# A five-stage transformer block on one core: where the gate and up weights are rounded, how the down weights travel, and how context rows are weighed

## The chip, the cores and the metric

The kernel runs on one core of a Trainium2 chip. TensorE (PE; its weight loads are listed as PEld), VectorE (DVE), ScalarE (ACT) and GpSimd (POOL) run their own instruction streams and meet at semaphores; SyncE (SP) issues nearly all DMA transfers. The metric is device microseconds (us) of one execution of the whole program. The outputs must be those of the reference.

## What is computed

The inputs are x (32 batches, 100 rows, 512 columns), a context of 361 rows of 512 columns for each batch, and the weights. Cut to its core:

```
# L0, first half: decay scan over the context, mean over time; added to x, layernorm
s_t = sigmoid(decay) * s_(t-1) + (ctx_t @ W_in.T + b_in);  summary = mean_t(s_t @ W_out.T + b_out)
x1  = x + tanh(g0) * (layernorm(x + summary) * gamma + beta)
# L0, second half: mixture of 16 experts, 2 for each row, and a shared feed-forward
x2  = x1 + tanh(g) * (sum of 2 chosen experts (inner width 352) + shared (inner width 704))
# L1, first half: attention of 100 rows over 361 context rows and the 100 rows themselves
x3  = x2 + tanh(g) * softmax(q @ [ctx; -k].T / sqrt(512)) @ [ctx; v] @ wo.T     (as the kernel arranges it)
# L1, second half: block-scaled 8 bit feed-forward, inner width 2048
def _mx_dequant(t):      # blocks of 32 along the last axis
    scales = max(max_abs(block) / 448, 1e-30)
    return float8_e4m3(block / scales) * scales
g, u = (_mx_dequant(h) @ _mx_dequant(w).T for w in (gate_w, up_w))     # both (2048, 512)
out  = x3 + tanh(g_ffn) * (_mx_dequant(silu(g) * u) @ _mx_dequant(down_w).T)
```

The scan and the mean are linear, so the summary is a weighted sum over the 361 context rows, taken ahead of the two 512x512 matrices. The rounded weights of the last half depend on nothing but the inputs: they can be made at any time before the last stage.

## The kernel before, in words

`program` runs five stages one after the other. Each is a block of its own: all engines meet before the next one starts. Products of the main stages are made in bf16 with a high and a low part of each operand (HI and LO), three matmuls for each product (PAIRS). The eight PSUM banks are shared by all stages.

**Stage 1, `summary_phase`** (0 to 162 us of the profiled execution). It has 16 rounds, `part(t, k)`. In a round SP loads one 128-row tile of the gate weights and one of the up weights into `wstage` (L226, L227) and the context rows of two batches into `crow` (L233, L235). PE weighs those two batches (L396): 3 float32 matmuls for each batch, with the stationary operand `wcol` of 4 columns, of which one is not zero, so that four batches collect in 4 rows of bank 0. DVE finds the block scales of both weight tiles (`mx_scales`, L93 to L97) and rounds (`mx_round`, L104 to L111); POOL subtracts and multiplies back (L263, L266); PE turns both tiles (L404, 8 transposes); ACT writes the high part into `gateT` and `upT` (L293), DVE the low part (L338). Every second round ACT takes the four weighed rows out (L290), PE turns them (L385) and ACT keeps them (L279). Behind the rounds come the products with the two matrices (L437), one after the other, and the summary. In a trace each of these float32 matmuls of L396 and L437 has two records. SP's loads of round t wait for `round_done` of round t-2 ahead of the context rows, so weights and context go at one pace.

**Stage 2, `route_phase`** (162 to 622 us): rows, routing, shared feed-forward. The change leaves its code alone.

**Stage 3, `expert_phase`** (622 to 873 us): 16 rounds, one for each expert, with one 128x512 piece of the down weights of the last stage beside: DVE rounds it (`mx_piece`), POOL scales it (L1141), PE turns it (L1305), ACT and DVE write `downT` in SBUF (`mx_hi` L1164, `mx_low` L1221). `downT` stays in SBUF until the last stage.

**Stage 4, `attention_phase`** (873 to 1459 us): 8 groups (t) of 4 batches (i), in one software pipeline. For batch b, PE runs `attend(b-1)` (L1824), `score(b)` (L1838), `output(b-1)` (L1851), `turn_prob(b)` (L1862), `turn_rows(b+4)` (L1780), `new_values(b+1)` (L1806), and at the end of a group `project(t+1)` (L1794, 96 matmuls in 8 pieces q, banks 4 and 5 in turn). The keys of a batch reach PE turned: ACT and POOL split the context rows into `V` (L1617, L1559), and SP transposes `V` by DMA into the single buffer `KT` (`turn_keys`, L1482), which waits until `score(b)` has read the batch before. SP's order in a batch is: `send_x2` (L1460), `turn_keys(b+1)`, `load_ctx(b+3)` (L1471, L1473), send `x3` (L1523), `load_pick` (L1451), `load_xin` (L1454), wait until `x3` has landed, load `xres` (L1536). DVE's order is: `attended_lo` (L1706), `nmax` (L1744, L1747), `new_values_lo`, `norm`, `inverse`, low part of `pT` (L1754), `rows_lo` (L1688), `add` (L1719), `gathered` (L1668), `moments` (L1674), and at the end of a group `project_lo` (L1696, 8 times).

**Stage 5, `mx_phase`** (1459 us to the end): 25 row tiles through gate and up (L2131) and down (L2143).

## Time and profile before

| what | value |
|---|---|
| median of 3 runs | 2279.53 us (2279.42 to 2279.7) |
| the profiled execution, whole time | 2274.15 us |
| its span in the trace | 2272.4 us |
| PE busy | 1986.0 us, 87% |
| DVE busy | 1451.4 us, 64% |
| POOL busy | 798.3 us, 35% |
| ACT busy | 574.6 us, 25% |
| main DMA queue, share of 16 engines' span | 43.9% |
| HBM read, written | 166.68 MB, 62.70 MB |

All rows come from the one profiled execution. Since all engines meet between the stages, the time is a sum over five stages, and each stage has its own bound: the shares over the whole span hide that. So the views are read by stage: busy time by window, then in each stage the waits, and the instructions in order of time. A row's "idle before" says how long the engine had nothing to do ahead of an instruction and what released it. A busy PE is not PE at its peak, because ends of matmuls are modelled and overlap.

### The profile page before, as it was taken

Reading aid. Unit: us, or ns where it says so; the run is one execution under the profiler, and the core shown is the slowest. Engines: PE = TensorE matmul, PEld = TensorE weight load, DVE = VectorE, ACT = ScalarE, POOL = GpSimd, SP = SyncE. Lnnn points to the kernel's source line nnn. Section 1 sums busy time; section 2 is a strip of 40 time slices with the busy share of each in tenths; the row PEclk is TensorE's granted clock in tenths of the full one; section 3 lists DMA queues with packets and bytes.
Section 4 is the critical chain, followed back from the end, with each engine's and each line's share of the span. In section 5 each row is a group of like instructions: output and inputs, shape, how many; then the busy total and the mean of one; then the engine's idle time right before and its main releaser. Section 6 shows DMA issues by size and latency. Waiting matters only on the chain. (4 is left out here: it accounts for less than half of the span.)

```text
span 2272.4 us, 35937 instructions
## 1 busy us (share of the span) xinstructions
PE 1986.0 (87%) x12303; PEld 1122.4 (49%) x12303; DVE 1451.4 (64%) x2430; ACT 574.6 (25%) x1085; POOL 798.3 (35%) x632
## 2 busy tenths in 40 slices
PE   6872799899889993898898898599999999999998
PEld 1221445645467772566566666444444444444443
DVE  8967666774268884444454454367777777777774
ACT  1112122212156662332232332211111111111110
POOL 4545443343022334333343432123333333333332
PEclk9985899999989997899999999899999999999999
DMA  8737341322178874566878676313332333332322
GB/s 279 241 118 247 93 140 60 108 72 71 34 250 258 257 248 118 135 145 156 184 157 158 162 159 133 99 38 71 68 72 61 69 69 69 66 71 58 73 60 51
DMA packets 363337, 282.85 MB, mean 124 GB/s; under 512 B 249767, under 2 KB 274343, under 8 KB 363249
## 3 DMA queue, kind: packets, MB, share of 16 engines
q1 hardware_dynamic: 353104, 260.12, 43.9%
q0 software_dynamic: 10144, 21.53, 3.5%
q8 instruction: 59, 0.97, 0.2%
q14 instruction: 30, 0.24, 0.0%
HBM read 166.68 MB, written 62.70 MB: 101 GB/s over the span
## 5 line engine op out<-in xcount | busy, mean ns | idle before, releaser
L2131 PE MATMUL bank<-gateT,xqT 128*128 128x512 bf16 x1200 | 277.6, 381 | 24.2 <-DMA xqT<-mxb 20.3
L2131 PE MATMUL bank<-upT,xqT 128*128 128x512 bf16 x1200 | 275.3, 379 | 0.0
L2143 PE MATMUL bank<-downT,mhT 128*128 128x512 bf16 x1200 | 269.1, 381 | 6.6 <-DMA mhT<-hb 6.6
L2131 PEld LDWEIGHTS bank<-gateT,xqT 128*128 128x128 bf16 x1200 | 117.6, 98 | 168.4 <-DMA xqT<-mxb 20.8
L2012 POOL TENSOR_TENSOR hq<-hr,hscale 128x1024 f32<-128x1024 f32 x50 | 95.6, 1911 | 293.1 <-DVE hr L2093 293.1
L2143 PEld LDWEIGHTS bank<-downT,mhT 128*128 128x128 bf16 x1200 | 117.9, 98 | 150.0 <-DMA mhT<-hb 7.1
L2131 PEld LDWEIGHTS bank<-upT,xqT 128*128 128x128 bf16 x1200 | 117.4, 98 | 141.7 <-issue 0.2
L1559 POOL TENSOR_TENSOR V<-arow,V 128x512 bf16<-128x512 f32 (+1 forms) x96 | 108.2, 1156 | 157.9 <-ACT V L1617 157.9
L2083 DVE TENSOR_TENSOR hraw<-mact,bank 128x512 f32<-128x512 f32 x100 | 68.2, 682 | 129.7 <-ACT mact L2046 129.7
L2046 ACT ACTIVATE mact<-bank 128x512 f32<-128x512 f32 x100 | 59.3, 593 | 324.4 <-PE bank L2131 324.3
L1794 PE MATMUL bank<-xgT,wT 128*128 128x400 bf16 x768 | 133.3, 336 | 2.5 <-DVE xgT L1688 1.3
L1330 PE MATMUL bank<-xsT,gu 128*128 128x256 bf16 (+1 forms) x1152 | 130.7, 275 | 0.9 <-DVE xsT L1254 0.8
L2015 POOL TENSOR_TENSOR hb<-hq,hb 128x1024 bf16<-128x1024 f32 x50 | 106.5, 2130 | 64.9 <-ACT hb L2042 64.9
L1330 PEld LDWEIGHTS bank<-xsT,gu 128*128 128x128 bf16 (+1 forms) x1152 | 117.0, 107 | 17.0 <-issue 6.2
L942 PE MATMUL bank<-xT,gs 128*128 128x384 bf16 (+3 forms) x720 | 113.9, 310 | 9.8 <-DVE hs L770 8.7
L1838 PE MATMUL bank<-KT,qT 128*100 128x361 bf16 x384 | 79.4, 367 | 44.3 <-DMA KT<-V 44.2
L942 PE MATMUL bank<-xT,us 128*128 128x384 bf16 (+3 forms) x720 | 110.3, 304 | 0.0
L958 PE MATMUL bank<-ds_,hsT 128*128 128x512 bf16 (+1 forms) x450 | 106.8, 390 | 0.0
L1794 PEld LDWEIGHTS bank<-xgT,wT 128*128 128x128 bf16 x768 | 75.6, 99 | 59.5 <-issue 2.2
L396 PE MATMUL bank<-crow,wcol 128*4 128x512 f32 (+1 forms) x192 | 92.9, 636 | 11.5 <-DVE wcol L332 11.5
L2042 ACT ACTIVATE hb<-hq 128x1024 bf16<-128x1024 f32 x50 | 52.8, 1055 | 182.0 <-POOL hq L2012 182.0
L942 PEld LDWEIGHTS bank<-xT,gs 128*128 128x128 bf16 (+1 forms) x720 | 71.3, 102 | 47.9 <-issue 15.0
(253 smaller groups left out, 3501.0 us busy)
## 6 DMA issues: line engine op xcount, KB each, us to landing
crow<-in_ctx SPq DMA_DIRECT2D x32, 512.0 KB, 4.8
arow<-in_ctx SPq DMA_DIRECT2D x32, 512.0 KB, 4.3
gu_raw<-in_L_ffn_w_gate SPq DMA_DIRECT2D x16, 704.0 KB
gu_raw<-in_L_ffn_w_up SPq DMA_DIRECT2D x16, 704.0 KB
slots_d<-zeros SPq DMA_DIRECT2D x4, 2048.0 KB
xs<-slots_d SPq DMA_DIRECT2D x16, 512.0 KB
down_raw<-in_L_ffn_w_down SPq DMA_DIRECT2D x16, 512.0 KB, 4.5
eout_d<-eo SPq DMA_DIRECT2D x32, 256.0 KB, 2.1
```

Source lines behind the costliest of these rows:

```text
L396: ins = pe.matmul(bank[0][0:4, :], wcol[0:rows, r, m, :], crow[m][0:rows, r, :], start=m == 0 and r == 0, stop=m == 3 and r == 2)
L942: ins = pe.matmul(bank[2 * (q % 2) + v][0:rows_, 0:tn * P].rearrange("r (t q) -> r t q", q=P), w_[:, w, c, i0:i0 + rows_], xT[:, t0:t0 + t ...
L958: ins = pe.matmul(bank[4 + j % 3][:, :], hT[0:rows_, a, c, j * P:(j + 1) * P], ds_[0:rows_, w, c, :], start=n == 0, stop=n == 17)
L1330: ins = pe.matmul(bank[(k + m) % 2][0:rows, u * CAP:(u + 1) * CAP], gu[k][:, w, u, c, i0:i0 + rows], xsT[k][:, a, c, :], start=n == 0, sto ...
L1559: pool.tensor_tensor(V[k][0:rows, r, LO, :], crow[k][0:rows, r, :], V[k][0:rows, r, HI, :], ALU.subtract).then_inc(v_lo, 1)
L1794: ins = pe.matmul(bank[4 + q % 2][:, 0:NB * S], wT[:, h, c, w, (q % DC) * P:(q % DC + 1) * P], xgT[u][:, a, c, :], start=n == 0, stop=n == 11)
L1838: ins = pe.matmul(bank[0][0:S, at:at + n_], qT[:, a, c, i * S:(i + 1) * S], rhs, start=n == 0, stop=n == 11)
L2012: pool.tensor_tensor(blocks(hq[j][:, :]), blocks(hr[:, :]), wide(hscale[:, :], MXB), ALU.mult).then_inc(hdq_done, 1)
L2015: pool.tensor_tensor(hb[j][:, LO, :], hq[j][:, :], hb[j][:, HI, :], ALU.subtract).then_inc(hq_lo, 1)
L2083: dve.tensor_tensor(hraw[:, v * D:(v + 1) * D], act_g[v][:, :], bank[2 + v][:, :], ALU.mult).then_inc(h_done, 1)
L2131: ins = pe.matmul(bank[2 * u + v][:, :], xqT[k][:, a, c, :], w[:, h, c, i0:i0 + D], start=n == 0, stop=n == 11)
L2143: ins = pe.matmul(bank[6 + k][:, :].rearrange("p (r q) -> p r q", r=4), hT[j][:, a, c, :], downT[:, h, 2 * j + c // 4:16:4, c % 4, :], sta ...
```

## The change

Three things are done, with what they need in buffers and semaphores.

1. **Gate and up weights.** `summary_phase` no longer loads or rounds them. `attention_phase` does: 32 tiles of 128x512, four in each group (2 gate, 2 up). SP loads tile (t+1, i) at the head of batch i of group t. DVE's seven steps are spread over the batches and, `beside(t, q)`, over the 8 pieces of `project_lo`; POOL subtracts and scales (`scale_tile`); PE turns a tile behind `score` into bank 4 or 5 (`turn_tile`); ACT and DVE write the high and low parts (`tile_hi`, `tile_lo`). The first two pieces of `project` wait until `tile_lo` has read these banks.
2. **Down weights.** `expert_phase` writes a turned piece into one of two buffers `dnT` and SP sends it to DRAM (`down_d`, 256 KB each, 16 of them), at the end of a round. `mx_phase` loads all of it (2 MB high, 2 MB low) in its first tile, ahead of the first `down`.
3. **Context rows.** `summary_phase` takes four batches at once, 8 rounds, written out. `wcol` has 32 columns, of which the first is not zero. Batch j of the four goes to partitions 32j to 32j+31 of a bank: four column strips of PE, each with its own accumulation, in the order r outer, j inner. There are 8 row buffers instead of 4, and loads wait for the weighing two rounds before.

```diff
@@ summary_phase, SP
+                for t in range(FOURS):                     # FOURS = B // 4
+                    if t >= 2:
+                        sp.wait_ge(row_mm, t - 1)
+                    for j in range(4):
+                        m = t % 2 * 4 + j
+                        sp.dma_start(crow[m][:, 0:2, :], ctx[4 * t + j, 0:256, :].rearrange("(c p) d -> p c d", p=P)
+                                     ).then_inc(row_a[m], 16)
+                        sp.dma_start(crow[m][0:LAST, 2, :], ctx[4 * t + j, 256:CTX, :]).then_inc(row_a[m], 16)
...
@@ summary_phase, PE
+                def weigh(t):
+                    for j in range(4):
+                        pe.wait_ge(row_a[t % 2 * 4 + j], 32 * (t // 2) + 32)
+                    if t >= 2:
+                        pe.wait_ge(four_out, t - 1)
+                    for r, (_, rows) in enumerate(CT):
+                        for j in range(4):
+                            ins = pe.matmul(bank[t % 2][32 * j:32 * j + 32, :], wcol[0:rows, r, :],
+                                            crow[t % 2 * 4 + j][0:rows, r, :], start=r == 0, stop=r == 2)
+                    ins.then_inc(row_mm, 1)
+                for t in range(FOURS):
+                    weigh(t)
+                    if t >= 1:
+                        turn_four(t - 1)
+                    if t == 4:
+                        squares()
+                turn_four(FOURS - 1)
@@ expert_phase, SP, at the end of part(t, k)
+                    if later(t, 1):
+                        send_mx(t - 1, 1 - k)
...
+                def send_mx(t, k):
+                    sp.wait_ge(wT_hi, t + 1)
+                    sp.wait_ge(wT_lo, t + 1)
+                    sp.dma_start(down_d[:, :, bass.ds(t, 1), :].rearrange("p h a n -> p h (a n)"),
+                                 dnT[k][:, :, :, :].rearrange("p h c i -> p h (c i)")).then_inc(dnT_out[k], 16)
@@ attention_phase, SP
+                def load_tile(t, n):
+                    src, _, at = tile_of(t, n)
+                    if beyond(t, 1):
+                        sp.wait_ge(w_left, t * TILES - TILES + n + 1)
+                        apart(sp)
+                    sp.dma_start(wsrc[n][:, :], src[bass.ds(at * P, P), :]).then_inc(w_in[n], 16)
                 send_x2(NB, 0)
+                for n in range(TILES):
+                    load_tile(0, n)
                 def part(t, _):
                     for i in range(NB):
                         b, k = t * NB + i, i % 2
+                        if not last_of(t, GR):
+                            load_tile(t + 1, i)
                         if beyond(b, 1) and inside(b + AHEAD - 1, B):
                             send_x2(b + AHEAD - 1, k)
@@ attention_phase, POOL
+                def scale_tile(t, n):
+                    s = t * TILES + n
+                    pool.wait_ge(w_round, s + 1)
+                    pool.tensor_tensor(wq_[n][:, :], wq_[n][:, :], wsrc[n][:, :], ALU.subtract).then_inc(w_left, 1)
+                    pool.wait_ge(w_left, s + 1)
+                    apart(pool)
+                    pool.tensor_tensor(blocks(wq_[n][:, :]), blocks(wq_[n][:, :]), wide(wscale[n][:, :], MXB),
+                                       ALU.mult).then_inc(w_dq, 1)
...
+                for n in range(3):
+                    scale_tile(0, n)
...
+                        if i == 2:
+                            scale_tile(t, 3)
+                        if i == 3 and not last_of(t, GR):
+                            for n in range(3):
+                                scale_tile(t + 1, n)
@@ attention_phase, ACT and DVE, behind rows_hi and rows_lo
+                        tile_hi(t, i)
...
+                        tile_lo(t, i)
@@ attention_phase, DVE
                         dve.tensor_tensor(w[:, LO, q % DC, :], bank[4 + q % 2][:, 0:NB * S],
                                           w[:, HI, q % DC, :], ALU.subtract).then_inc(qk_lo, 1)
+                        beside(t, q)
+                def beside(t, q):
+                    if q in (0, 3):
+                        tile_blocks(t, q // 3)
+                    if q in (1, 4):
+                        tile_divided(q // 3)
+                        tile_step(q // 3)
+                    if q in (2, 5):
+                        tile_rounded(q // 3)
+                    if q == 5:
+                        tile_blocks(t, 2)
+                    if q == 6:
+                        tile_divided(2)
+                    if q == 7:
+                        tile_step(2)
+                        tile_rounded(2)
...
+                        if i == 0:
+                            tile_blocks(t, 3)
+                        if i == 1:
+                            tile_divided(3)
+                            tile_step(3)
+                        if i == 2:
+                            tile_rounded(3)
@@ attention_phase, PE
+                        if q < 2 and later(t, 1):
+                            pe.wait_ge(w_lo, t * TILES - 1 + q)
...
                         score(b, i)
+                        turn_tile(t, i)
                         if beyond(b, 1):
                             output(b - 1)
...
+                def turn_tile(t, n):
+                    s = t * TILES + n
+                    pe.wait_ge(w_dq, s + 1)
+                    if beyond(t, 1) or n >= 2:
+                        pe.wait_ge(w_lo, s - 1)
+                    for c in range(DC):
+                        ins = pe.transpose(bank[4 + n % 2][:, c * P:(c + 1) * P], wq_[n][:, c * P:(c + 1) * P],
+                                           ident[:, :])
+                    ins.then_inc(w_ps, 1)
@@ mx_phase, SP: load_down(HI) behind turn_rows(0, 0), load_down(LO) behind turn_rows(1, 1)
+                def load_down(h):
+                    sp.dma_start(downT[:, h, :, :, :].rearrange("p a c i -> p (a c i)"),
+                                 down_d[:, h, :, :].rearrange("p a n -> p (a n)")).then_inc(downT_in, 16)
@@ mx_phase, PE, down()
+                    if isinstance(t, int) and t == 0 and j == 0:
+                        pe.wait_ge(downT_in, 32)
```

`tile_blocks` is `mx_scales` on one tile (L93, L95, L97), `tile_divided` the multiplication of L104, `tile_step` the two operations of L106 and L109, `tile_rounded` the addition of L111.

## Rows read from the trace of the kernel before

**Rows 1.** The page, busy tenths in 40 slices of 56.8 us: PE.

```profile
PE   6872799899889993898898898599999999999998
```

**Rows 2.** By window: length, busy us of PE to POOL, clock, DMA share, GB/s.

```profile
0.00:162.00 162.00, 125.11 (x404) 39.35 (x404) 139.39 (x167) 28.83 (x60) 71.22 (x42) 0.95 0.68 212
...
622.00:872.00 250.00, 224.18 (x1824) 173.06 (x1824) 190.67 (x304) 150.90 (x240) 70.45 (x48) 0.97 0.76 239
...
876.00:1459.00 583.00, 490.56 (x4096) 341.75 (x4096) 260.31 (x544) 169.72 (x385) 206.25 (x224) 0.92 0.68 151
```

**Rows 3.** SP's own waits in stage 1: us in total, times, longest.

```profile
SPq L226 <- DVE wr L111: 52.3, 14, 5.0
```

**Rows 4.** Groups of stage 1: count | busy us, mean ns | idle before.

```profile
L104 DVE TENSOR_TENSOR wr<-wstage,inv 128x1024 f32<-128x1024 f32 x16 | 40.3, 2519 | 0.6
...
L111 DVE TENSOR_TENSOR wr<-wr,wm 128x1024 f32<-128x1024 f32 x16 | 19.6, 1226 | 0.5
```

**Rows 5.** Busy us by window, 20 to 40 us, columns as in Rows 2.

```profile
20.00:40.00 20.00, 16.49 (x54) 5.29 (x55) 19.52 (x21) 3.98 (x8) 10.04 (x5) 0.91 1.04 337
```

**Rows 6.** In order of time, stage 1: start us, us, engine, line.

```profile
4.08 0.43 SPq L233 DMA_DIRECT2D crow<-in_ctx  x1
...
142.20 5.32 PE L396 MATMUL bank<-crow,wcol 128*4 128x512 f32 x12
...
149.45 3.59 PE L437 MATMUL bank<-WT,sumT 128*32 128x512 f32 x8 [0.57 <-ACT sumT L279]
...
162.24 0.33 SPq L563 DMA_DIRECT2D gw<-in_L_ffn_gate_w  x1
```

**Rows 7.** In order of time, attention: scores [idle before <- releaser].

```profile
1211.25 3.07 PE L1838 MATMUL bank<-KT,qT 128*100 128x361 bf16 x12
...
1223.99 2.04 PE L1838 MATMUL bank<-KT,qT 128*100 128x361 bf16 x12 [1.08 <-DMA KT<-V]
...
1237.93 3.40 PE L1838 MATMUL bank<-KT,qT 128*100 128x361 bf16 x12 [3.30 <-DMA KT<-V]
...
1278.46 2.00 PE L1838 MATMUL bank<-KT,qT 128*100 128x361 bf16 x12
...
1421.41 2.01 PE L1838 MATMUL bank<-KT,qT 128*100 128x361 bf16 x12
...
1431.51 2.01 PE L1838 MATMUL bank<-KT,qT 128*100 128x361 bf16 x12
```

**Rows 8.** SP's own waits in attention, 940 to 1400 us.

```profile
SPq L54 <- DMA x_d<-xres: 99.7, 27, 6.5
```

**Rows 9.** In order of time: end of an expert round; start of attention.

```profile
853.90 2.30 SPq L1125 DMA_DIRECT2D eout_d<-eo  x2
...
854.89 0.68 DVE L1221 TENSOR_TENSOR downT<-bank,downT 128x512 bf16<-128x512 f32 x1
...
873.62 1.56 SPq L1451 DMA_DIRECT2D apick<-pick_d  x4
```

**Rows 10.** In order of time: the same steps as added, elsewhere in the kernel.

```profile
869.88 0.63 PE L1305 MATMUL bank<-ident,edq 128*128 128x128 f32 x4
...
1464.56 0.69 DVE L93 TENSOR_REDUCE xamax<-mxn 128x16 f32<-128x512 f32 x1
...
1468.15 0.69 DVE L2079 TENSOR_TENSOR mxr<-mxr,mxm 128x512 f32<-128x512 f32 x1
...
1468.92 1.05 POOL L2002 TENSOR_TENSOR mxq<-mxr,xscale 128x512 f32<-128x512 f32 x1 [4.98 <-DVE mxr L2079]
...
1470.70 1.15 POOL L2007 TENSOR_TENSOR mxb<-mxq,mxb 128x512 bf16<-128x512 f32 x1 [0.74 <-ACT mxb L2036]
```

**Rows 11.** In order of time, attention: DVE in a projection and behind a score.

```profile
1194.82 0.57 DVE L1696 TENSOR_TENSOR qT<-bank,qT 128x400 bf16<-128x400 f32 x1 [1.46 <-ACT qT L1605]
...
1226.63 0.64 DVE L1744 TENSOR_REDUCE anmax<-bank 100x1 f32<-100x461 f32 x1 [2.58 <-PE bank L1838]
```

**Rows 12.** In order of time, last stage: the first product with the down weights.

```profile
1510.65 5.34 PE L2143 MATMUL bank<-downT,mhT 128*128 128x512 bf16 x24
```

More of the change, by code:

```diff
@@ L174, in sem @@
             return nc.alloc_semaphore(f"summary_{name}")
-        crow = [sb(f"crow{k}", [P, 3, D]) for k in range(4)]
+        crow = [sb(f"crow{k}", [P, 3, D]) for k in range(8)]
         wrow = sb("wrow", [P, CTX])
@@ L300, in part @@
                                            ).then_inc(sq_ev, 1)
-                repeat(act, Steps(act, None), 16, part, unroll=2, tail=2)
-                keep_four(16)
+                keep_four(FOURS - 1)
                 act.wait_ge(fin_ps, 2)
@@ L377, in turn_four @@
                 def turn_four(t):
-                    pe.wait_ge(four_out, t)
-                    if later(t, 3):
-                        pe.wait_ge(four_kept, t - 2)
-                    apart(pe)
+                    pe.wait_ge(four_out, t + 1)
+                    if t >= 2:
+                        pe.wait_ge(four_kept, t - 1)
                     for c in range(DC):
-                        ins = pe.transpose(bank[3][:, c * 4:c * 4 + 4], four[:, c * P:(c + 1) * P],
-                                           ident[0:4, 0:4])
@@ L387, in turn_four @@
-                    ins.then_inc(four_ps, 2)
-                def part(t, k):
-                    if k == 0 and later(t, 2):
-                        turn_four(t)
-                    for i in range(2):
-                        pe.wait_ge(row_a[2 * k + i], t * 16 + (32 if k == 0 else 16))
-                        m = 2 * k + i
-                        for r, (_, rows) in enumerate(CT):
-                            ins = pe.matmul(bank[0][0:4, :], wcol[0:rows, r, m, :], crow[m][0:rows, r, :],
-                                            start=m == 0 and r == 0, stop=m == 3 and r == 2)
-                        ins.then_inc(row_mm, 1)
-                    pe.wait_ge(dq_done, t + 1)
-                    for n in range(2):
-                        if later(t, 1):
-                            pe.wait_ge(wT_lo, 2 * t - 1 + n)
-                        for c in range(DC):
-                            ins = pe.transpose(bank[1 + n][:, c * P:(c + 1) * P], dq[k][:, n, c * P:(c + 1) * P],
-                                               ident[:, :])
-                        ins.then_inc(wT_ps, 1)
-                    if isinstance(t, int) and t == 14:
-                        squares()
+                        ins = pe.transpose(bank[2 + t % 2][:, c * P:(c + 1) * P], four[t % 2][:, c * P:(c + 1) * P],
+                                           ident[:, :])
@@ L420, in squares @@
                             ins.then_inc(sq_ps, 1)
-                repeat(pe, Steps(pe, None), 16, part, unroll=2, tail=2)
-                turn_four(16)
+                for t in range(FOURS):
+                    weigh(t)
+                    if t >= 1:
+                        turn_four(t - 1)
+                    if t == 4:
+                        squares()
+                turn_four(FOURS - 1)
                 pe.wait_ge(sq_ev, 8)
@@ L1050, in expert_phase @@
         wamax, winv = sb("eamax", [P, D // MXB]), sb("einv", [P, D // MXB])
+        dnT = [sb(f"dnT{k}", [P, 2, DC, P], BF16) for k in range(2)]
+        dnT_out = [sem(f"dnT_out{k}") for k in range(2)]
         wst_in = sem("wst_in")
@@ L1209, in part @@
                         split_down(t + 1)
-                repeat(act, Steps(act, None), E, part, unroll=2, tail=2)
-                mx_hi(E - 1)
+                repeat(act, Steps(act, None), E, part, unroll=2, head=4, tail=2)
+                mx_hi(E - 1, 1)
                 squares_hi(E - 1)
```

206 lines of the change are left out of this document (96 added, 110 removed).

## The prediction, made before the changed kernel was run

> **What bounds the kernel now.** I read the page's slices first: PE is at 6 to 8 tenths in the first three slices, which are stage 1, at 2 in the fourth, and at 8 to 9 in most of the later ones [rows 1]. All engines meet between stages, so the window view came next, by stage [rows 2]. In stage 1 (0 to 162) DVE is busy 139.4 of 162 us, in the expert stage PE 224.2 of 250, in attention PE 490.6 of 583. So one pace per stage: DVE rounding weights, then PE, then PE with something else in 92 us of idle time. What ends last in each stage I read from waits and from rows in order of time.
>
> Stage 1: SP stands 52.3 us in all until DVE has rounded a tile, ahead of the context loads [rows 3]. Two DVE additions or multiplications of the same 128x1024 size take 2519 and 1226 ns [rows 4]; the longer one runs while POOL scales. Rounding sets the pace; the loads could go faster, for a window of this stage moved 337 GB/s at a DMA share of 1.04, against 212 GB/s over the stage [rows 2, 5].
>
> Attention: the scores of a group of four start at 1211.25, 1223.99, 1237.93 and one step later, the next group at 1278.46: 67.2 us. Two of the four steps end in a wait for the transposed keys, 1.08 and 3.30 us here [rows 7], and so it is in most groups; the step with the projection does not wait. In the last group, where loads have run out, a step takes 10.10 us [rows 7]: PE's own length. SP waits 99.7 us in 27 batches, 3.7 us each, for x3 to land before it can go on to the next transposes [rows 8]. So two of four steps are paced by SP's order and the DMA queues, two by PE.
>
> **The change part by part.** Stage 1, loads. Context is 32x361x512x4 = 23.66 MB, the two squares 2.10 MB: 25.76 MB, at 337 GB/s 76.4 us. Context loads start near 4 us now [rows 6]; the five small ones ahead shrink to three, but data take time to land, so I keep 4. With 310 GB/s it is 83 us. I take 80: loads end at 84. Weights (8.39 MB) and DVE's rounding leave the stage, and nothing else of DVE is in the loop.
>
> Stage 1, PE. 12 records, two batches, take 5.32 us [rows 6]: 0.443 us each, 24 for four batches. Bounds for a round of four: 10.64 us if the strips do not run abreast, 2.66 if all four do. Loading four batches takes 2.96 MB / 337 GB/s = 8.8 us. Below 8.8 loads set the pace, above it PE. No row shows strips of this kind; 6.1 of the 8.0 us between the bounds lie below 8.8, so I take loads as the pace and half the long bound, 5.3 us, behind the last load: 89. From the end of weighing (147.52) to the first product with a square is 1.93 us, from there to the next stage 12.79 [rows 6]; both stay, 104. One us more for PE at its lower clock behind short bursts (the 8 records of 3.59 us would be 7.2 at half clock, the upper end): 105 instead of 162.2. **-57**, bounds -52 and -60.
>
> By the Trainium skill, "TensorE: Matmul & The Clock Gate", Part 3: Packing small matmuls, outputs in distinct 32-column strips run concurrently, and three of them measured 2.38x. By that a round would take 10.64/2.38 = 4.5 us or less, an estimate from that page, and the first rival below would be less likely; no run here shows it yet.
>
> Expert stage. Each of 16 rounds sends 256 KB more, 0.8 us at 337 GB/s beside a DMA share of 0.76 [rows 2]. SP leaves its two result transfers at 856.2, DVE has written the low part by 855.6 [rows 9], so SP's new wait costs nothing; its issue delays the next round's weight load by some 0.45 us. PE has cover in most rounds. I take +3, bounds 0 and 12 (0.8 us in 15 rounds). The last piece goes out only after its low part and must land before attention starts at 873.62 [rows 9]; two or three issues of 0.43 and a landing: +2.
>
> Attention, per tile. PE: four float32 transposes, 0.63 us with their tail [rows 10]; I take 0.6. DVE: the seven steps from L93 to L111 take 3.59 us, and the low part 0.68 [rows 9, 10]: 4.27, 137 us for 32 tiles. POOL: 1.05 and 1.15 us [rows 10], 70 us in all. DVE is busy 260 of 583 us now, POOL 206 [rows 2], so both fit by volume. By place: in a projection piece DVE idles 1.46 us before its 0.57 us [rows 11], 2.03 in all, and PE looks at it one piece later; the longest inserted parcel is 1.8 us (addition, then scales of the next tile). That fits with the slack of the double bank. Behind a score DVE idles 2.58 us [rows 11] and gets 0.68 plus at most 1.6 per batch. So DVE is covered; if the cover goes, each uncovered us per tile costs 32. POOL's values(b+1) wait at most behind one scaling at the end of a group, in the step where keys have slack. SP waits for POOL's subtraction of the tile before; that one runs in the batch before, and nothing of SP's is late by it.
>
> Attention, per step. PE-paced steps: 0.6 us each, two per group. Key-paced steps: PE's 0.6 hides in the wait, but SP issues one more load (0.43 us as in [rows 6]) ahead of send_x2 and of the transposes, and 256 KB take 0.8 us of queues. Bounds 0 (the load lands while SP waits for x3) and 1.25; I take 1.0, since these steps run at SP's pace [rows 7, 8]. Seven groups: 7 x (1.2 + 2.0) = 22.4, last group 4 x 0.6 = 2.4: **+25**, bounds 11 and 28.
>
> Start of attention: the first four tiles are loaded late on SP, and the first projection's pieces wait behind them on DVE; behind that the first scaling stands in front of values(1) on POOL and so of the second batch's keys. Bounds 2 and 10, **+6**. This is DVE's longest new wait: behind it are `qk_lo` of all pieces, and PE waits for these.
>
> Last stage: 4.2 MB of down weights, 12.5 us of loads, are issued in the first tile, each half behind the transposes that matter; the first use is at 1510.65, 50 us into the stage [rows 2, 12]. 0, upper bound 4.
>
> Sum: 2274.15 - 57 + 3 + 2 + 25 + 6 = 2253.2 for the profiled execution, -21. The median before is 5.4 above that execution; the same -21 on 2279.5 gives **2258.5**.
>
> **The rivals.** (B) The strips do not run abreast: the change doesn't do what its third part says. Stage 1 is then PE's: first four loaded at 13, 8 rounds of 10.64, turning 8 x 0.6, squares (32 transposes) 8 x 0.6, tail 14.7: 122 to 123, -39 instead of -57. Total -3: **2276.5**. For it: two records per float32 matmul, all in order on one engine. Against it: 10.64 must not shrink even by a fifth.
>
> (C) The key-paced steps take nothing: the load lands in SP's wait of 3.7 us. -14 more in seven groups, -4 at the start, -5 in the expert stage and its end: -44, **2235.5**. For it: that wait [rows 8]. Against it: the load is issued behind the wait, not in it.
>
> (D) DVE and POOL stand in each other's way. A DVE operation with two inputs took 2519 instead of 1226 ns beside POOL [rows 4]. If each of POOL's two new operations holds DVE up for its length on the path, 2.20 us per tile, that is 70 us: +49 in all, **2328.5**, slower. It decides from 0.66 us per tile (21/32). For it: DVE has two chains that PE waits for, low parts and maxima. Against it: 2.58 us of idle per batch behind a score, and the waits for keys, have to be used up first [rows 7, 11].
>
> The Trainium skill, "SBUF — State Buffer", section Who interferes with whom, says that a DVE instruction with two SBUF inputs and a GpSimd instruction that reads SBUF block each other for a whole instruction. By that page (D)'s mechanism exists and only its place is open; the pair of durations in stage 1 agrees with it.
>
> **How the numbers follow.** Forecast 0.60, B 0.15, C 0.15, D 0.10. The forecast's own range, from its terms' bounds, is 2241 to 2277. 0.2% of the time, 4.6 us, is about what can be told from no change. Faster by more: 0.57 + 0.05 of B + all of C = 0.77; within: 0.02 + 0.06 of B = 0.08; slower: 0.01 + 0.04 of B + 0.10 of D = 0.15. The range takes in C, the forecast, B and the lower part between B and D: 2235 to 2289.
>
> **What would show it.** The first transfer of the routing stage at 105 (123 under B), with DMA near a share of 1 in stage 1. Starts of two batches' records of L396's successor less than 0.2 us apart if strips run abreast, 0.44 if not. Attention longer by 31 (about 13 under C, 100 under D); groups of 70.4 us instead of 67.2; waits for keys no shorter. In the projections DVE's idle time before each low part mostly gone, PE's still near 0; if PE waits there for DVE, D is at work. The expert stage within 5 us. The prediction is wrong if loads in stage 1 stay near 250 GB/s without DVE's brake (84 becomes 107), or if DVE's parcels reach PE's chain.

## The result, and the profile after

The changed kernel takes 2260.59 us (median of 4 runs, 2259.18 to 2262.31) against 2279.48 us for the kernel before beside it (4 runs): a ratio of 0.9921, 95% interval 0.9904 to 0.9939. The forecast was 2258.5 us. Five more rounds, later, gave 2254.49 against 2271.05 us, ratio 0.9925 (0.9903 to 0.9947).

By stage, from each stage's first transfer to the next one's, in us. "Again" is the profiled execution of the same program in those later rounds:

| stage | before | after | again | change | forecast |
|---|---|---|---|---|---|
| 1, summaries | 162.2 | 107.5 | 107.3 | -55 | -57 |
| 2, routing | 459.5 | 457.5 | 457.5 | -2 | 0 |
| 3, experts | 251.9 | 258.2 | 256.6 | +5 to +6 | +5 |
| 4, attention | 585.7 | 625.3 | 614.4 | +29 to +40 | +31 |
| 5, last | 813.0 | 812.1 | 813.6 | -1 to +1 | 0 |

The page of the changed kernel, busy time by engine and the slices of PE and of its clock:

```profile
span 2260.6 us, 35814 instructions
...
PE 1927.7 (85%) x12227; PEld 1119.5 (50%) x12303; DVE 1466.8 (65%) x2539; ACT 575.1 (25%) x1085; POOL 812.1 (36%) x664
...
PE   3527998988799846789988889599999999999998
...
PEclk8758999999899977989999999899999999999999
```

PE has fewer busy slices at the start than in [rows 1]: stage 1 is two slices long, not three. The routing stage, which the change leaves alone, took 457.5 to 461.7 us in the profiles of all runs here, so its -2 shows nothing.

The windows of stages 1, 3 and 4 (length; busy us of PE, PEld, DVE, ACT, POOL; clock; DMA share; GB/s), which answer to [rows 2]:

```profile
0.00:107.00 107.00, 53.37 (x276) 17.85 (x276) 10.09 (x20) 11.93 (x28) 3.11 (x10) 0.82 0.79 242
...
565.00:823.00 258.00, 220.31 (x1808) 172.86 (x1824) 191.96 (x304) 152.21 (x240) 70.47 (x48) 0.97 0.78 249
823.00:1448.50 625.50, 513.95 (x4224) 360.83 (x4224) 405.71 (x800) 185.55 (x417) 289.50 (x292) 0.91 0.67 154
```

In stage 1 DVE falls from 139.4 to 10.1 us. In attention it does 145 us more, POOL 83, and PE 23. A window inside stage 1 and what PE waits for there:

```profile
20.00:80.00 60.00, 30.45 (x184) 11.79 (x184) 0.47 (x1) 8.40 (x19) 0.00 (x0) 0.76 1.04 321
```

```profile
PE bank L325 <- DMA crow<-in_ctx: 48.3, 8, 14.9
```

The loads run at a share of 1.04 and 321 GB/s, and all eight rounds of weighing wait for them. The last round and what follows, in order of time (start, us, engine, line):

```profile
87.63 0.23 PEld L325 LDWEIGHTS bank<-crow,wcol 128*32 128x32 f32 x8 [4.04 <-issue]
87.66 5.14 PE L325 MATMUL bank<-crow,wcol 128*32 128x512 f32 x24 [3.83 <-DMA crow<-in_ctx]
88.49 0.22 PEld L325 LDWEIGHTS bank<-crow,wcol 128*32 128x32 f32 x4 [0.63 <-issue]
89.34 0.22 PEld L325 LDWEIGHTS bank<-crow,wcol 128*32 128x32 f32 x4 [0.63 <-issue]
...
92.73 1.44 PE L336 MATMUL bank<-ident,four 128*128 128x128 f32 x8
```

The 24 records go in six slots of 0.855 us, four weight loads in each: four strips at a time, at the lower clock (0.85 is twice the 0.43 of a record of 512 columns at the full one). The mean granted clock is 0.76 of full over 20 to 80 us, where PE is busy 30.45 of 60 us; in the run with one strip, below, it is 0.98 over 20 to 100 us, where PE is busy 77.5 of 80. The sixth of the eight rounds ran at the full clock and took 2.78 us, the others 4.46 to 5.35.

Attention, SP's own waits from 876 to 1436 us, which answer to [rows 8]:

```profile
SPq L54 <- DMA x_d<-xres: 117.2, 30, 7.0
SPq L54 <- PE bank L1892: 97.1, 11, 16.0
SPq L54 <- POOL V L1535: 18.1, 10, 2.5
SPq L54 <- POOL awq L1553: 14.0, 7, 9.5
```

The last two are new: SP waits for values and for a weight tile from POOL. The start of one group, POOL first, then SP, then PE's scores of the second context:

```profile
1114.08 1.27 POOL L1553 TENSOR_TENSOR awq<-awq,awsrc 128x512 f32<-128x512 f32 x1 [2.84 <-DVE awq L1708]
1115.50 1.05 POOL L1556 TENSOR_TENSOR awq<-awq,awscale 128x512 f32<-128x512 f32 x1
1116.50 3.57 POOL L1535 TENSOR_TENSOR V<-arow,V 128x512 bf16<-128x512 f32 x3
```

```profile
1117.73 4.08 SPq L1454 DMA_TRANSPOSE KT<-V  x3
```

```profile
1125.81 1.52 PE L1892 MATMUL bank<-KT,qT 128*100 128x361 bf16 x7 [2.03 <-DMA KT<-V]
```

POOL scales the third weight tile of the new group ahead of the values of its second context; keys and scores come late by it. Before the change, these transposes start 2.9 us after the scores of the first context, on the average of seven groups; here they start 4.7 us after them. The mean length of each step from scores to scores, over seven groups:

| step | before | after | again | forecast change |
|---|---|---|---|---|
| 1st to 2nd context | 11.13 | 12.82 | 12.67 | +0.6 |
| 2nd to 3rd | 14.81 | 16.25 | 14.75 | +1.0 |
| 3rd to 4th | 14.07 | 14.13 | 14.51 | +1.0 |
| 4th to next group | 27.79 | 28.66 | 28.66 | +0.6 |
| seven groups | 474.7 | 503.0 | 494.2 | +22.4 |

In the kernel before, the steps to the third and to the fourth context wait for keys in most groups; these the forecast took as paced by keys, the other two as paced by PE. The columns "after" and "again" are a warning: one program's seven groups differ by 9 us between two executions, nearly all in the step to the third context (19.9 and 12.8 us in the first group alone). A difference of that size in one profile shows nothing; the step to the second context, in contrast, is 12.65 to 12.84 us in all four profiles of this attention stage (these two and the two of the experiments on stage 1).

### The profile page after: what moved, and what is told of

It is laid out like the page before. It is cut to its first block and busy times, and to the rows that moved or that the text cites. A ratio compares the mean times of both kernels' runs of the same rounds, so it can differ in the third digit from the quotient of the medians.

```text
span 2260.6 us, 35814 instructions
## 1 busy us (share of the span) xinstructions
PE 1927.7 (85%) x12227; PEld 1119.5 (50%) x12303; DVE 1466.8 (65%) x2539; ACT 575.1 (25%) x1085; POOL 812.1 (36%) x664
## 5 line engine op out<-in xcount | busy, mean ns | idle before, releaser
L2203 PE MATMUL bank<-gateT,xqT 128*128 128x512 bf16 x1150 | 266.4, 381 | 28.1 <-DMA xqT<-mxb 21.9
L1892 PE MATMUL bank<-KT,qT 128*100 128x361 bf16 x384 | 80.9, 372 | 51.9 <-DMA KT<-V 51.8
L894 PE MATMUL bank<-ds_,hsT 128*128 128x512 bf16 (+1 forms) x440 | 102.1, 382 | 1.3 <-issue 0.4
L636 ACT ACTIVATE sg<-bank 128x384 f32<-128x384 f32 (+3 forms) x60 | 26.2, 437 | 265.8 <-PE bank L878 265.8
```

The source lines that it names most:

```text
L894: ins = pe.matmul(bank[4 + j % 3][:, :], hT[0:rows_, a, c, j * P:(j + 1) * P], ds_[0:rows_, w, c, :], start=n == 0, stop=n == 17)
L1892: ins = pe.matmul(bank[0][0:S, at:at + n_], qT[:, a, c, i * S:(i + 1) * S], rhs, start=n == 0, stop=n == 11)
L2203: ins = pe.matmul(bank[2 * u + v][:, :], xqT[k][:, a, c, :], w[:, h, c, i0:i0 + D], start=n == 0, stop=n == 11)
```

## Experiments

All are edits of the changed kernel unless said; the diffs are cut to the lines that matter. Each ratio is to the kernel before, with its 95% interval; the changed kernel's own is 0.9925 (0.9903 to 0.9947), so two variants can be told apart from about 0.35%, 8 us. The kernel before took 2271.05, 2268.66 and 2273.59 us beside the three groups of runs, so variants of different groups are compared by their ratios, at 22.5 us to 1%.

**The changed kernel again.**

> The changed kernel once more, beside the three that follow, so that they have it on the same chip. Both theories expect 2255 to 2262 us, 17 to 23 us under the kernel before.

2254.49 us, ratio 0.9925, 16.6 us under the kernel before: the level lies just below the range, the difference just short of it.

**One strip instead of four.** `wcol` is [128, 3, 4, 4] again with the weights on its diagonal:

```diff
-  pe.matmul(bank[t % 2][32 * j:32 * j + 32, :], wcol[0:rows, r, :], crow[...],
-            start=r == 0, stop=r == 2)
+  pe.matmul(bank[t % 2][0:4, :], wcol[0:rows, r, j, :], crow[...],
+            start=r == 0 and j == 0, stop=r == 2 and j == 3)
```

> The first stage of the changed kernel, but its weighing goes through one strip of four columns, as in the kernel before, and not through four strips. Theory (the four strips run abreast, and only so are the loads the bound of the first stage): a round of 24 records takes 24 times 0.43 to 0.44 us, that is 10.5 us, in place of 5, eight rounds 84 us, so PE ends them some 14 us later; the routing stage starts at 119 to 124 us in place of 107.45, and the time is 2272 to 2278 us. Rival (the loads end the stage in either form, so the strips buy nothing and only the rounding that left the stage does): routing starts at 106 to 109 us, time as that of the changed kernel within 2 us.

2275.47 us, ratio 1.0021 (1.0003 to 1.0039); routing starts at 128.3 us. The last round here, and PE's waits in the stage:

```profile
101.87 12.04 PE L326 MATMUL bank<-crow,wcol 128*4 128x512 f32 x24 [2.18 <-DMA crow<-in_ctx]
```

```profile
PE bank L326 <- DMA crow<-in_ctx: 19.2, 4, 14.9
```

12.04 us against 5.14, and PE waits for loads in four rounds, no longer in eight. The whole gain of the change hangs on the strips: without them, stage 1 gains 34 us and the rest gives them back. The stage came out 4 us longer than the theory's upper end. Four of the eight rounds took the expected 10.46 us, the first two 23.18 together, the third 12.16 and the last 12.04 (granted clock 0.93 over 90 to 115 us), and between the rounds PE spends another 9.8 us on turns and waits.

**Context loads of rounds 3 to 8 cut to 16 rows.**

```diff
-  sp.dma_start(crow[m][:, 0:2, :], ctx[4 * t + j, 0:256, :]...)
+  h = P if t < 2 else 16
+  sp.dma_start(crow[m][0:h, 0:2, :], ctx[4 * t + j, 0:256, :]...[0:h])
```

> The first stage of the changed kernel with the context loads of rounds 3 to 8 cut to 16 rows each; the weighing then works on stale rows, so the summaries are wrong. Theory (loads of 20 MB at 315 to 330 GB/s bound the first stage): it ends at 60 to 75 us in place of 107, the weighing rounds following one another at 4.5 to 5.4 us. Rival (the weighing, eight rounds at the low clock with their turns, is the bound already or lies close behind): 95 us or more.

The rows left out make the summaries wrong. 2229.31 us, a single run; the stage ends at 82.09, 25 us earlier, between the theory's range and the rival's. So the loads were the bound of the changed kernel, but the range was too low: I left out the 17 us from the start of the last round to the end of the stage, and the wait for two full rounds of loads at the start. Its last round:

```profile
64.65 2.78 PE L328 MATMUL bank<-crow,wcol 128*32 128x512 f32 x24 [2.51 <-DMA crow<-in_ctx]
```

The same 24 records at the full clock: 2.78 us, near the 2.66 that the prediction gave as lower bound for four strips abreast.

**The third scaling behind the norm of the first context.**

```diff
+  if i == 0:
+      scale_tile(t, 2)
   if i == 3 and not last_of(t, GR):
-      for n in range(3):
+      for n in range(2):
           scale_tile(t + 1, n)
```

> The changed kernel, with GpSimd's subtraction and scaling of a group's third weight tile moved from the end of the group before to the first context of the group, behind its values and its norm. Theory (the third scaling stands ahead of the values of the second context on GpSimd's queue and makes the step from the first to the second context of each group bound by the keys): the wait of the scores for KT at the second context (2.0 us in 7 groups) goes below 0.5, that step goes back from 12.8 to 11.1 to 11.7 us, and the time falls by 7 to 12 us, to 2249 to 2254. Rival (the keys of that context are late by their own loads and the queue of SyncE, or what the step gives comes back in the next, where the keys are always late): the time stays within 2 us of the changed kernel's.

2247.72 us, ratio 0.9894 (0.9870 to 0.9918): 7 us by the medians, less than can be told apart. The transposes for the second context start 2.8 us after the scores again, and that step fell to 11.38 us as expected: the third scaling's place was its cause. But the next step rose to 16.47, and seven groups took 494.3. POOL now scaled ahead of the values for the third context; whether that is why the next step rose isn't shown, and the run with the scalings behind the values, below, speaks against it.

**Weight tiles loaded at the start of the stage.**

```diff
   load_ctx(0, 0)
+  for n in range(TILES):
+      load_tile(0, n)
...
   send_x2(NB, 0)
-  for n in range(TILES):
-      load_tile(0, n)
```

> The changed kernel, with the first four weight tiles of the attention stage loaded at its start, behind the first context, and not after the first four rows. Theory (VectorE stands 5.3 us at the first tile's load in front of the second low part of the projections, and TensorE 3.8 us behind it): both waits go, attention starts its first scores 3.5 to 5 us earlier, the time falls by 3 to 5 us to 2256. Rival (a megabyte of loads at the start delays the gathered rows and the first context by as much, 1 MB at 330 GB/s being 3.2 us): within 1.5 us of the changed kernel.

2251.02 us, ratio 0.9910 (0.9888 to 0.9931), not told apart. In the trace the wait of PE for the low part (4.42 us in the repeat) is gone, and the first scores come 66.9 us into the stage instead of 69.5; the other 1.8 us went elsewhere. The second picks, now issued behind these loads, go out 23.9 us into the stage instead of 20.1, and PE's waits for the first rows grew by 3.2 us.

**Weight tiles loaded behind the transposes.**

```diff
-  load_tile(t + 1, i)
   send_x2(...)
   turn_keys(b + 1, 1 - k)
+  load_tile(t + 1, i)
```

> The changed kernel, with each weight tile's load of the attention stage given by SyncE behind the three transposes of the next keys, and no longer ahead of them. Theory (the issue of that load and its wait, 0.66 us on SyncE's queue, stand ahead of the transposes in the steps that the keys pace: transposes begin 7.18 and 5.78 us after the scores before them, in place of 6.52 and 4.96 in the kernel before): both figures go back to 6.4 to 6.6 and 4.9 to 5.2, and the time falls by 5 to 10 us, two steps of seven groups by 0.66 at least. Rival (the transposes' start is set by the arrival of the row that SyncE waits for, and the keys by the transfer, so the issue is hidden): the time stays within 2 us of the changed kernel's.

2250.49 us, ratio 0.9931 (0.9909 to 0.9953); seven groups 495.6 us. Over groups two to seven, the transposes of the third context did start earlier (6.46 us after the scores before, not 7.18), those of the fourth did not (5.93, not 5.78), and the time didn't move: the theory falls, the issue of these loads costs nothing that can be seen here.

**Scalings directly behind the values.**

```diff
   values(b + 1, 1 - k)
+  if i in (0, 2):
+      scale_tile(t, 2 + i // 2)
   fetch(...); norm(...)
-  if i == 2:
-      scale_tile(t, 3)
   if i == 3 and not last_of(t, GR):
-      for n in range(3):
+      for n in range(2):
           scale_tile(t + 1, n)
```

VectorE divides the fourth tile one step earlier and rounds it one step earlier.

> The changed kernel, with the third and the fourth scaling of a group on GpSimd put directly behind the values of the first and the third context, ahead of GpSimd's gathers and its norm; VectorE rounds the fourth tile one step earlier for it. In the run with only the third scaling moved behind the norm, the step to the second context fell from 12.7 to 11.4 us, but it then stood ahead of the values of the next, and that step rose from 14.8 to 16.5. Theory (GpSimd's values have to find it idle at every step): both steps keep their gain, 11.2 to 11.7 and 14.5 to 15.2 us, seven groups take 482 to 487 us in place of 494, and the time falls by 8 to 12 us. Rival (the steps that the keys pace take back what the first gives, whatever GpSimd does, since the chain of the keys through SyncE is the longer one): seven groups at 492 to 496 us, time within 3 us of the changed kernel's.

2245.34 us, ratio 0.9886 (0.9860 to 0.9912): 9 us under the changed kernel, at the edge of what can be told. The profiled execution, the slowest of its six, has 11.60 us for the first step but 16.39 for the second, seven groups in 493.8. No scaling stands ahead of the third context's values here, and their transposes start earlier than in the repeat (5.9 us after the scores, not 6.7), yet the second step is as long as with the third scaling behind the norm. So POOL's place doesn't explain that step. In the time inconclusive on its own.

**Both moves, and the first tiles loaded behind the first eight picks.** The moves are the loads behind the transposes and the scalings behind the values.

> The changed kernel with both moves together, and the first four tile loads given behind the first eight pick loads, not behind the first context's row (in the run with them at the stage's start VectorE's wait went, but the second picks and gathers came 2 us later). If all three costs are separate: 2232 to 2240 us. If the steps' costs overlap: 2242 to 2248 us. If the theory of the start holds, scores begin 65 to 66.5 us into the stage, in place of 69.5.

2240.46 us, ratio 0.9873 (0.9852 to 0.9894), 12 us under the changed kernel. The first scores come 62.1 us into the stage, 7.4 earlier than in the repeat and more than expected; seven groups take 492.0. So the start was mended and the groups hardly were. SP's only long waits from 940 to 1380 us, apart from those for PE, are now these:

```profile
SPq L54 <- DMA x_d<-xres: 93.3, 24, 5.8
```

POOL holds up nothing of SP's any more; the write of the last result does. PE's wait for keys, from 950 to 1375 us, is 24.4 us, against 39.2 in the repeat, while PE now stands 16.3 us in 8 times ahead of its product with `oT`.

**A second residual buffer alone.** The next residual is loaded into the other buffer, so SP waits for the write of two contexts before, not of the last:

```diff
-  sp.wait_ge(x3_out, b * 16)
-  sp.dma_start(xres[:, :], x2_d[...]).then_inc(xres_in, 16)
+  if beyond(b, 2):
+      sp.wait_ge(x3_out[k], dma_count(b - 2, k))
+  sp.dma_start(xres[k][:, :], x2_d[...]).then_inc(xres_in[k], 16)
```

> The changed kernel with the second residual buffer alone. Theory as in the run before it: the third and fourth context's keys come earlier, but the step to the second context keeps its 12.7 us, since GpSimd's third scaling still stands ahead of the values: seven groups 475 to 485 us in place of 494, time down by 8 to 18 us. Rival: within 3 us of the changed kernel's.

2250.39 us, ratio 0.9887 (0.9857 to 0.9917); in the trace seven groups take 495.0 us. SP's waits in it, 940 to 1380 us:

```profile
SPq L54 <- PE bank L1894: 87.2, 18, 12.2
SPq L54 <- POOL awq L1555: 53.9, 12, 7.5
SPq L54 <- POOL V L1537: 19.5, 14, 2.5
```

The wait for the write is gone, and the wait for POOL has taken its place: 53.9 us for a weight tile that POOL has yet to subtract, ahead of the transposes on the same queue, and 19.5 for values. The step to the second context stays at 12.88, as expected, but the groups don't get the 10 to 20 us that were expected of them; the time is 9 us under the changed kernel, at the edge of what can be told.

**All of it together.**

> All three moves together, and a second buffer for the residual rows of the attention stage, so that SyncE no longer waits for the write of one context's result before it loads the next residual and, behind it, turns the keys. Theory (in the steps to the third and fourth context the keys are paced by SyncE's queue, where the wait for that write, 3.7 to 4.0 us each in 25 steps, stands ahead of the transposes, which therefore begin 6.2 us after the scores before them, while these end after 2.6): the transposes of the third context begin 3 to 4.5 us after the scores, its wait for KT falls from some 3 us to under 1, seven groups take 465 to 478 us in place of 492, and the time is 2218 to 2230 us, 10 to 22 under that of the three moves alone. Rival (the transfers of the keys themselves, or GpSimd's values, are late anyway): seven groups 488 to 494 us, time within 4 us of the three moves alone.

2217.12 us (2208.01 to 2220.41), ratio 0.9743 (0.9719 to 0.9767). It beats both kernels: by 1.8%, some 41 us, the changed one, and by 56 us the one before. SP's waits in the same stretch, and below them PE's from 950 to 1375:

```profile
SPq L54 <- PE bank L1893: 161.3, 27, 19.9
SPq L54 <- DVE xres L1765: 28.1, 16, 4.2
SPq L54 <- POOL V L1537: 1.2, 4, 0.3
```

```profile
PE bank L1906 <- issue: 20.7, 10, 3.2
PE bank L1893 <- DMA KT<-V: 6.9, 2, 4.2
```

SP now waits for the scores themselves, which is as early as keys can be turned: the transposes for the second and third contexts start 2.8 us after the scores before. That is earlier than expected (3 to 4.5 us), and the gain over the run with both moves, 29 us by the ratios, is larger. PE's wait for keys is 6.9 us, against 24.4 with both moves and 39.2 in the repeat of the changed kernel. The first scores come 64.2 us into the stage, 2.1 later than with the same start in the run above, so this figure scatters too. Seven groups take 467.1 us, and the stage 581.3, less than before the change with all rounding in it. Neither remedy did much alone in the groups (492.0 and 495.0); POOL and the write stood one behind the other ahead of the same transposes. Which of the two moves the second buffer needs isn't separated: with the buffer alone, SP waits most for POOL at the tile load ahead of the transposes, which moving the loads may cure without moving the scalings.

**The down weights through DRAM, on the kernel before.**

> The kernel before, with one part of the change alone: the rounded down weights go to DRAM in the expert stage and are loaded in the last. Theory (16 stores of 256 KB on SyncE's queue, with their issue of 0.54 to 0.69 us, push back the next expert's weight loads, and ScalarE's wait for them grew from 30.2 to 37.3 us): the expert stage takes 256 to 258 us in place of 251.9, the last stage the same within 1 us, the first and the attention stage the same, and the time is 4 to 7 us above the kernel before, ratio 1.002 to 1.003. Rival (the longer expert stage of the changed kernel belongs to the other layout of its buffers, or is scatter of one execution): within 1 us of the kernel before, stage at 252 to 253 us.

2274.85 us, ratio 1.0007 (0.9990 to 1.0024); the expert stage takes 255.8 us, 3.9 more than before, the last 812.6. The stage's growth is thus mostly this part's, at the low end of what was expected; in the time it can't be told from nothing.

**Rounding on 32 of 512 columns.** In `tile_blocks`, `tile_divided`, `tile_step`, `tile_rounded` and `scale_tile`:

```diff
-  wsrc[n][:, :], wq_[n][:, :]
+  wsrc[n][:, 0:MXB], wq_[n][:, 0:MXB]
```

> The changed kernel, but VectorE and GpSimd round only the first 32 of 512 columns of each weight tile in the attention stage, so the gate and up weights are wrong in the others; loads, TensorE's turns, ScalarE's high and VectorE's low parts are all there. Theory (most of the cost of the rounding in the attention stage is GpSimd's place ahead of the values and the 4 us of VectorE for each tile, with 3 us of VectorE's wait for the first tile that stays): seven groups 480 to 486 us in place of 494, the first step 11.2 to 11.7 us, time 8 to 16 us under the changed kernel. Rival (the cost lies in TensorE's turns, their evictions and the extra loads): seven groups 490 us or more, time within 4 us of it.

The other 480 columns are left out, so their weights are wrong. 2232.70 us, ratio 0.9821 (0.9795 to 0.9847), 1.04% or some 24 us under the changed kernel, more than expected. Seven groups take 475.8 us; before the change they took 474.7 (475.4 in the profile with the down weights through DRAM). With loads, PE's turns, ACT's and DVE's evictions all there, the groups cost what they did without them. It is the seven DVE and two POOL operations of a tile, at the places they have in the changed kernel, that keep the groups from absorbing the rest.

That doesn't make the turns free beside this work. PE in the seven groups, us:

| kernel | length | busy | idle | busy with turns of weight tiles |
|---|---|---|---|---|
| before | 474.7 | 425.3 | 49.4 | 0 |
| changed, repeat | 494.2 | 442.4 | 51.8 | 19.1 |
| narrow rounding | 475.8 | 433.6 | 42.3 | 18.3 |

The turns are there in both; they overlap other records in part. In the repeat nearly the whole growth is busy time of PE, 17.1 of 19.5 us; in the narrow run PE's waits shrink and make room. A run with the rounding and without the turns would have split the two, and there is none.

## Why the prediction came out right, and where its reasons did not

**Stage 1.** Right in mechanism and size: -55 for -57. Loads at 321 GB/s are the pace, and they can be because four strips run abreast. The last round starts at 87.7 us (forecast 84), takes 5.1 (5.3), and the rest takes 14.7 (14.7). The 5.3 was luck: it was half of the long bound, taken because no row showed strips. All four do run abreast, and the round takes twice the 2.7 of the short bound because it ran at the lower clock. Rival B falls by the one-strip run, which gives back 21 us by the medians; B had priced it at 18. The Trainium skill, "TensorE: Matmul & The Clock Gate", Part 3: Packing small matmuls, measures 2.38x for three column strips. Here four go in one slot, 2.78 us at the full clock for what takes 24 x 0.443 = 10.6 us in a row, 3.8x. The prediction's estimate from it, 4.5 us or less, holds for the rounds at the full clock, and not for those at the lower one (up to 5.35).

**Expert stage, routing, last stage.** +5 to +6 for +5; -2 and about 0 for 0. As forecast.

**Start of attention.** The first scores come 70.9 and 69.5 us into the stage, 63.1 before: +7.8 and +6.4 for +6. As forecast, DVE waited for the first tile and PE for DVE, 4.4 us in the repeat. With the loads issued first that wait is gone, so the order on SP was its cause. The other 2 us lie in PE's wait for the first rows (22.2 us before, 25.2 in the repeat, 23.8 to 26.4 in variants); their cause stays open.

**The groups.** +28.3 and +19.5 for +22.4: a right sum from wrong terms. The forecast made it of PE's turns in two steps (0.6 each) and SP's loads in the other two (1.0 each). The run with the loads moved shows no gain, so the 1.0 for loads has nothing behind it: the step to the fourth context, one of its two, grew by 0.1 to 0.4, and the one to the third by 1.4 in one profile and not at all in the other. Of the two steps with a turn in the sum, the one to the next group grew by 0.9, more than the 0.6, and the one to the second context by 1.5 to 1.7, from another cause. In the narrow run turns and loads together cost 1 us in seven groups, not 22. Where PE alone sets the step, in the last group, the turn does cost: a step of 10.6 us against 10.1 [rows 7]. What it costs in the seven groups beside the full rounding stays open: by PE's busy time most of the growth, by the narrow run nothing that isn't absorbed.

The step that failed is "POOL's values(b+1) wait at most behind one scaling at the end of a group, in the step where keys have slack". The scaling of the third tile ends inside the first step of the next group, and that step had no slack: it went from 11.1 to 12.7 us and from paced by PE to paced by keys (scores waited 4.1 us for them in seven such steps before, 12.4 in the repeat). This is 11 of the 19.5 us of the repeat. Nor was it so that nothing of SP's is late by POOL's subtraction: SP stood 14.0 us in 7 times for it in the first profile, 4.6 in 4 in the repeat. Moving the scaling gave the step back and not the time: the steps that wait for keys anyway took it. DVE was covered in the changed kernel, as the prediction said: from 950 to 1375 us of the repeat, PE's waits for weight tiles and ahead of the product with `oT` are 1.9 and 1.4 us.

**Rival D** was put too high by its price, 2.20 us per tile, but its kind of cost was there: 18.4 us (494.2 less 475.8) over 28 tiles, 0.66 us each. That is the very figure from which D was to decide for no gain; the change still gained because this is nearly the whole growth of the groups and doesn't come on top of the forecast's 22.4. How much of this is POOL's place in front of the values and how much the mutual blocking of DVE and POOL isn't separated. The all-together run bears on it: with the right order on POOL and SP the wait that stays is PE's for `oT` (20.7 us in 10, L1906 above), and DVE operations that stretch beside POOL stand ahead of it. In the run with both moves, in order of time:

```profile
1247.57 3.82 POOL L1535 TENSOR_TENSOR V<-arow,V 128x512 bf16<-128x512 f32 x3
1247.64 2.74 DVE L1695 TENSOR_TENSOR awq<-awsrc,awinv 128x512 f32<-128x512 f32 x1
...
1250.41 0.57 DVE L1750 TENSOR_TENSOR oT<-bank,oT 128x400 bf16<-128x400 f32 x1
...
1251.09 2.76 PE L1904 MATMUL bank<-wT,oT 128*100 128x512 bf16 x12 [2.05 <-issue]
```

L1695 takes 2.74 us beside POOL's values and 0.72 on average in the changed kernel (its mean of 31 in attention); the low part of `oT` behind it is late, and PE waits 2.05 us. In the changed kernel it is another operation that stretches at this place, once in each of the seven groups, to 2.93 us from 0.43:

```profile
996.69 2.93 DVE L1704 TENSOR_SCALAR awsrc<-awsrc 128x512 f32<-128x512 f32 x1
997.07 3.55 POOL L1535 TENSOR_TENSOR V<-arow,V 128x512 bf16<-128x512 f32 x3
999.65 0.57 DVE L1750 TENSOR_TENSOR oT<-bank,oT 128x400 bf16<-128x400 f32 x1
```

That is 17.5 us of DVE in seven groups, nearly hidden there, since PE waits for keys anyway.

**Rival C** named the right fact, that the load is hidden, and the wrong outcome, since the groups paid for something else.

**What stays open.** The second residual buffer wasn't tried on the kernel before, which stands 3.7 us at the same wait [rows 8] and has no POOL work in front of its keys. So nothing here says that the change is worth 56 us; by itself it is worth 17 to 19. Nor is it shown how much of the groups' growth is PE's turns and how much the rounding (the narrow run removes DVE's and POOL's work together, and no run removes the turns), nor which part of that work counts. Nor is it shown why three transposes take 4.1 us of SP's queue in one step and 6 or 7 in another, which makes most of the scatter.

## What to carry to other kernels

Work moved beside a busy stage has to be costed by its place on every queue, not by volume: find the step with no slack and ask what stands ahead of the transfer that paces it. When two waits stand in series ahead of one transfer, taking away either shows little, and both together show far more than the sum; a null result for one remedy doesn't clear the wait that it removes. To price an inserted piece of work, shrink its operations and keep their semaphores: one such run showed that the turns and loads are absorbed when this work is thin. It prices the piece in its surroundings, not each term by itself: waits that shrink can hide what another engine still pays.

## What the runs showed of the hardware

A DVE operation with a single input was held up beside POOL as well. Groups of the attention stage, DVE (count | busy us, mean ns | idle), after:

```profile
L1704 DVE TENSOR_SCALAR awsrc<-awsrc 128x512 f32<-128x512 f32 x31 | 30.7, 991 | 1.1
...
L95 DVE TENSOR_SCALAR awscale<-awamax 128x16 f32<-128x16 f32 x31 | 13.6, 439 | 1.1
L1701 DVE TENSOR_SCALAR awsrc<-awq 128x512 uint32<-128x512 uint32 x31 | 13.1, 424 | 0.8
```

L1701 and L1704 have the same shape. L1701 never takes over 428 ns. The mean of 991 of L1704 mixes two lengths: 24 of the 31 take 426 to 428 ns, and seven, one in each group, 2.92 to 2.93 us. One instance, in the run with the third scaling moved, where the line is L1706:

```profile
1053.10 0.73 POOL L396 TENSOR_TENSOR arstd<-arstd,apower 100x1 f32<-100x1 f32 x1
1053.43 2.93 DVE L1706 TENSOR_SCALAR awsrc<-awsrc 128x512 f32<-128x512 f32 x1
...
1053.81 3.55 POOL L1535 TENSOR_TENSOR V<-arow,V 128x512 bf16<-128x512 f32 x3
```

It takes 2.93 us. L95, on 16 columns, has a mean of 439 ns, where the same operation in the last stage takes 175. The Trainium skill, "SBUF — State Buffer", section Who interferes with whom, says that `tensor_scalar` can enter a mode that takes the pair shared with GpSimd, and that whichever comes second is held up for the whole instruction. The trace agrees, since L396 of POOL was under way, but the 2.5 us are longer than any one instruction of POOL there (0.73, and 1.18 for each piece of the values), so DVE was held over more than one, by these lengths.
